# A graph network on one core: the last convolution's loads of x are issued ahead of its stores, and two passes move from VectorE to GpSimd and ScalarE

## The diff under test

SyncE's order in the last convolution changes: in step k it issues the stores of fused group k-2 and plain group k-1, and then the loads of x of fused group k and plain group k+1. GpSimd multiplies the gathered rows of the last convolution by `scale_row`, two groups ahead, in place of VectorE. ScalarE converts the lane mask from uint8 to float32, one group ahead, in place of VectorE. The other convolutions keep their order. (In the kernel before, step k issued the load of x of plain group k+1, the store of plain group k, the load of x of fused group k and the store of fused group k-1, in this order.)

```diff
@@ SyncE, layer(s), step k
-                    if s == LAST and k < PLAIN - 1:
-                        load_x_p(k + 1)
-                    if k < PLAIN - 1:
+                    if s < LAST and k < PLAIN - 1:
                         store_p(m)
-                    if s == LAST and k > 0:
-                        load_x_f(k)
-                    if k > 0:
+                    if s < LAST and k > 0:
                         store_f(n - 1)
+                    if s == LAST:
+                        if k > 1:
+                            store_f(n - 2)
+                        if 0 < k < PLAIN:
+                            store_p(m - 1)
+                        if k > 0:
+                            load_x_f(k)
+                        if k < PLAIN - 1:
+                            load_x_p(k + 1)
                 if s == LAST:
                     load_x_p(PLAIN)
+                    store_f(fused(s, FUSED - 2))
@@ GpSimd
+            def scale_sources(n):
+                pool.wait_ge(got_loaded[n % 3], loads_of(n))
+                nc.gpsimd.tensor_tensor(got[:, n % 3, :, :], got[:, n % 3, :, :],
+                                        scale_row[:, :].unsqueeze(1).to_broadcast([P, QUAD, D]), ALU.mult).then_inc(
+                    got_scaled, 1)
...
                 for k in range(3):
                     collect(fused(s, k))
+                if s == LAST:
+                    pool.wait_ge(bn_row_out, s)
+                    for k in range(2):
+                        scale_sources(fused(s, k))
...
                     if k + 3 < FUSED:
                         collect(fused(s, k + 3))
+                    if s == LAST and k + 2 < FUSED:
+                        scale_sources(fused(s, k + 2))
@@ ScalarE
+            def find_same(n):
+                k = n % FUSED
+                act.wait_ge(f_summed, H * n)
+                nc.scalar.copy(same[:, :, :].rearrange("p c j -> p (c j)"),
+                               same_all[:, k * QUAD:(k + 1) * QUAD, :].rearrange("p c j -> p (c j)")).then_inc(same_made, 1)
...
                 high_p(m)
+                if s == LAST:
+                    find_same(n)
                 activate_p(m)
...
+                    if s == LAST and k + 1 < FUSED:
+                        find_same(n + 1)
                     if k + 1 < FUSED:
                         messages(n + 1)
@@ VectorE
-                find_same(n)
+                if s < LAST:
+                    find_same(n)
...
-                if s > 0:
+                if 0 < s < LAST:
                     dve.wait_ge(bn_row_out, s)
                     scale_sources(n)
...
-                    if s > 0 and k + 1 < FUSED:
+                    if 0 < s < LAST and k + 1 < FUSED:
                         scale_sources(n + 1)
...
-                        find_same(n + 1)
+                        if s < LAST:
+                            find_same(n + 1)
```

## What the kernel has to compute

```python
def conv(x, e, W, b):
    m = relu(x[src] + e)                       # gathered rows of x, one for each edge
    aggr = segment_sum(m, dst, num_segments=N)
    return relu((x + aggr) @ W + b)

init = x
for i in range(4):
    x = conv(x, e, W_conv[i], b_conv[i])
    e = relu(e @ W_edge[i] + b_edge[i])
    x = batch_norm(x, gamma[i], beta[i])       # over all nodes
x = conv(x, e, W_conv[3], b_conv[3])           # the last convolution
x = layernorm(init + (x + init))               # here: 2 * init + conv
x = layernorm(x + relu(x @ W + segment_sum((x @ M)[src], dst, N)))
```

## Where the time went without the edit

| what | before |
|---|---|
| median of 3 runs | 5452.48 us (5451.45 to 5455.38) |
| the profiled execution: time, span | 5455.66 us, 5453.9 us |
| busy over the span: TensorE, VectorE, ScalarE, GpSimd | 84%, 72%, 57%, 41% |
| mean granted TensorE clock over the span | 0.93 |
| stretch 3850 to 4500 us (last convolution): busy TensorE, VectorE, ScalarE, GpSimd | 419.7, 372.4, 314.5, 119.9 of 650 us |
| the same stretch: granted TensorE clock, DMA busy share, moved | 0.80, 0.52, 177 GB/s |
| ScalarE's cast of 128x512 f32 (mean) | 0.62 us |

### Its profile

The page is one execution under the profiler, slowest core; times in us unless marked ns, Lnnn a source line. Parts: engine busy times, 40 slices in busy tenths (PEclk is TensorE's granted clock), DMA queues, the critical chain, the costliest instruction groups (busy, mean ns, idle before and its releaser), DMA issues.

```text
span 5453.9 us, 81419 instructions
## 1 busy us (share of the span) xinstructions
PE 4594.9 (84%) x27711; PEld 3946.8 (72%) x27711; DVE 3900.6 (72%) x8457; ACT 3118.9 (57%) x5092; POOL 2247.6 (41%) x2231
## 2 busy tenths in 40 slices
PE   5358999989999989999999999766666666799997
PEld 2117888878888878888788888655555555688886
DVE  8996766668888878888788888665555555455554
ACT  0206666767777757777677777444444444455454
POOL 0207777756555523232133232211111110577776
PEclk9689999999999999999999999977887877999999
DMA  0107888877777757777677777445545544455553
GB/s 21 47 1 248 305 304 300 305 252 245 259 256 257 257 196 256 256 258 255 209 242 257 255 257 255 171 172 182 177 169 179 183 168 151 156 173 172 173 172 129
DMA packets 360064, 1129.13 MB, mean 207 GB/s; under 512 B 65713, under 2 KB 92050, under 8 KB 359394
## 3 DMA queue, kind: packets, MB, share of 16 engines
q1 hardware_dynamic: 257154, 862.14, 44.9%
q0 software_dynamic: 102496, 261.75, 15.6%
HBM read 655.05 MB, written 468.60 MB: 206 GB/s over the span
## 4 chain that ended last, share of the span: by engine, by line
PE 45%; POOL 20%; DVE 16%; issue 10%; DMA 6%; ACT 4%; SPq 0%; DVEq 0%; POOLq 0%; ACTq 0%
PE ps_c L383 8%; PE ps_c L385 8%; PE ps_c L384 8%; POOL out_nodes L706 7%; PE ps_b L851 7%; PE ps_a L821 7%; POOL got L646 7%; PE ps_d L828 5%; DMA x_in<-x_slots 4%; POOL rows_p L646 3%; POOL rows_f L646 3%; PE ps_b L828 2%; DVE ln_stats L1812 2%; ACT res_p L1210 2%; ACT res_f L1210 1%
## 5 line engine op out<-in xcount | busy, mean ns | idle before, releaser
L646 POOL DMA_INDIRECT got<-nodes,src_row x1000 | 1042.8, 1043 | 2435.2 <-PE ps_b L851 1853.9
L851 PE MATMUL ps_b<-same,got 128*128 128x128 f32 x4800 | 636.4, 290 | 36.1 <-DMA got<-nodes,src_row 16.6
L851 PEld LDWEIGHTS ps_b<-same,got 128*128 128x128 f32 x4800 | 613.5, 207 | 41.3 <-issue 27.1
L1165 ACT ACTIVATE out_f<-ps_c,bias 128x512 f32<-128x512 f32 x500 | 343.9, 689 | 399.0 <-PE ps_c L385 399.0
L821 PE MATMUL ps_a<-ident,rows_f 128*128 128x128 f32 x2400 | 352.3, 295 | 239.1 <-DVE zp_low L1771 239.1
L821 PEld LDWEIGHTS ps_a<-ident,rows_f 128*128 128x128 f32 x2400 | 307.0, 152 | 291.2 <-DVE zp_low L1771 260.9
L1115 ACT ACTIVATE z_f<-ps_a,scale 128x512 f32<-128x512 f32 x500 | 316.5, 684 | 332.6 <-PE ps_a L821 332.6
L1749 DVE TENSOR_TENSOR z_f<-ps_b,z_f 128x512 f32<-128x512 f32 x500 | 331.0, 686 | 170.8 <-PE ps_b L851 170.6
L383 PE MATMUL ps_c<-zf_high,wc_high 128*128 128x512 f32 x1000 | 444.4, 444 | 6.8 <-DVE zf_low L1764 6.8
L1122 ACT CAST zf_high<-z_f 128x512 fp32r<-128x512 f32 x500 | 299.3, 622 | 257.0 <-DVE z_f L1749 256.7
L383 PE MATMUL ps_c<-zp_high,wc_high 128*128 128x512 f32 x980 | 412.8, 421 | 18.3 <-DVE zp_low L1804 14.9
(11 more groups left out here) (343 smaller groups left out, 11706.3 us busy)
## 6 DMA issues: line engine op xcount, KB each, us to landing
nodes<-res_f SPq DMA_DIRECT2D x250, 512.0 KB, 4.3
rows_f<-nodes SPq DMA_DIRECT2D x250, 512.0 KB, 5.6
nodes<-res_p SPq DMA_DIRECT2D x245, 512.0 KB
rows_p<-nodes SPq DMA_DIRECT2D x245, 512.0 KB, 6.1
edge_t<-e_out SPq DMA_DIRECT2D x200, 512.0 KB, 3.3
ein<-edge_t SPq DMA_DIRECT2D x200, 512.0 KB, 5.5
x_in<-x_slots SPq DMA_DIRECT2D x99, 512.0 KB, 4.1
ein<-in_edge SPq DMA_DIRECT2D x50, 512.0 KB, 7.6
```

The costliest lines, as they stand in the source:

```text
L646: nc.gpsimd.indirect_dma_start(out=to, out_offset=None, in_=table, in_offset=bass.IndirectOffsetOnAxis(ap=index, axis=0)).then_inc(done, 16)
L851: last = nc.tensor.matmul(ps_b[:, h, c * P:(c + 1) * P], got[:, n % 3, c, h * P:(h + 1) * P], same[:, c, :], start=True, stop=True)
L1165: nc.scalar.activation(out_f[:, ho, :], ps_c[:, ho, :], ACT.Relu, bias=bias[:, ho:ho + 1]).then_inc(f_active, 1)
```

## A guess before measuring

The prediction took a ring of waits in the last convolution's 24.1 us step as the bound. 4.7 less 0.6 plus 0.9 gave 5.0 us over some 48 steps, 240 us, less a few: 5215 us, 5160 to 5285.

## Timing with the edit

Faster: a run takes 4.6% less time than it did.

The changed kernel takes 5202.62 us (median of 4 runs, 5201.78 to 5204.77), the kernel before beside it 5453.93 us. The ratio is 0.9539, with a 95% interval of 0.9522 to 0.9555: 4.6% or 251 us faster. The profiled execution has a span of 5200.7 us, against 5453.9 us.

What follows compares the result with a forecast made beforehand.

Steps and rivals of the forecast that it cites:

- The wait for x and the next limit: VectorE's 6.75 us idle for the fused group's x: at most 4.7 won, until TensorE returns the plain group's rows.
- ScalarE's conversion in the ring: ScalarE's new mask conversion, ahead of TensorE's turn back of the plain group's rows, takes about 0.6 us of the gain.
- the ring: Last convolution's path through a 24.1 us step: VectorE's row norms, TensorE's turn and message sums, ScalarE's normalizing, stores, x load.
- The moved passes bring nothing: VectorE's scaling (1.21 us) and mask converting (0.42 us) lie outside the ring and save nothing by themselves.
- The clock behind the shorter idle time: TensorE's 1.97 us turn nears 1.18 with 4.8 us less idle; sums gain similarly: up to 1.9 us, 0.9 counted.
- The sum: Gain over the last convolution's loop: 5.0 us a step over some 48 steps, 240 us.
- The first groups late: At the last convolution's start, GpSimd scales the first groups late, losing a few us.
- The way to a slower time: GpSimd's pass over gathered rows exceeds 18 us or holds up VectorE's memory accesses as long; chance of slower 0.03.

## Review

### Why the prediction was right

**The main cause.** The load of x of the fused group stood in SyncE's order behind a store that waits for ScalarE's normalizing of the same step, so VectorE waited about 7 us a step (190.7 us in 27 steps) for data whose slot had long been free (in the step shown its last read began 19 us before the load went out). With that one load issued ahead of the store, and nothing else changed, the kernel took 5152.5 us against 5455.5 us. That gains more than the whole change, with which it took 5202.6 us.

**The wait for x and the next limit: right.** It was forecast that 4.7 of the 6.75 us of one step would be won, up to the moment at which TensorE has turned the plain group's rows back. The piece from the start of that turn back to the plain group's add of x fell from 6.14 to 1.74 us (means of the steps between 3850 and 4250 us), by 4.4. The limit was the one named: the add now starts 0.1 us after the turn back ends. The missing 0.3 us are the turn back itself, whose mean went from 1.36 to 1.66 us.

**ScalarE's conversion in the ring: right in its place, too small in its price.** It was priced at 0.6 us a step, took 0.61 and moved the turn back by 0.52 on the mean. The turn back also became slower: its mean is 1.66 us, and 1.34 with the conversion put back on VectorE. Together that makes 0.8 us a step, and the times say the same: with the conversion put back on VectorE the time fell from 5202.6 to 5164.0 us, 0.8 us for each of 48 steps.

**The moved passes bring nothing: right.** With both passes moved and SyncE's old order kept the time was 5460.2 us, a ratio of 1.0009 (0.9999 to 1.0018). With both put back on VectorE and SyncE's new order kept it was 5155.0 us. So the change's gain of 251 us is about 300 us from the order, less 39 us for the mask on ScalarE and 9 us for GpSimd.

**The clock behind the shorter idle time: right in direction, counted at half.** TensorE's turn of the fused rows and the message sums behind it were expected to run faster with less idle time ahead of them; up to 1.9 us a step were named and 0.9 counted, without a row that says why half. The turn went from 1.95 to 1.09 us on the mean (in the steps shown the granted clock went from 0.50 to 1.00), the mean matmul of the message sums from 359 to 275 ns, and the piece from the turn to ScalarE's first normalizing shrank by 1.75 us. This is the term that was sized worst; the whole 1.9 would have been nearer. That the shorter idle time (5.1 us ahead of the turn before, 0.6 after) keeps the clock up is read from these rows; no run varied it by itself.

**The sum: close, in part by luck.** The forecast's sum for a step was 4.7 less 0.6 plus 0.9, 5.0 us; the steps between 3850 and 4250 us give 4.4 less 0.5 plus 1.75, about 5.6 us, and the whole loop, from its first fused add of x to its last, 5.4 us a step. So the time came out 12 us below the forecast of 5215 us mainly because the clock was counted 0.85 us a step too low. Three smaller misses went the other way and hid part of that: the wait and the conversion gave 0.2 us a step less than forecast, the steps at the loop's start gained less than the later ones, and the loop began later than allowed for.

**The first groups late: right in direction.** "A few" microseconds were allowed; the first messages waited 15.1 us for GpSimd's scaled rows, where VectorE had waited 7.3 us for the gathered ones, and the loop's first fused add came 9.3 us later, 2.1 of them lost before the last convolution began. With SyncE's new order and GpSimd's scaling as the only moved pass the time was 5164.0 us, against 5155.0 with no pass moved.

**The way to a slower time: did not come.** It needed a GpSimd pass of over 18 us; the pass took 2.37 us, inside the 1.3 to 4 us that were worked out from its casts. The Trainium skill, "GPSIMD Engine Reference", section "Elementwise — side-by-side cycle accounting", gives 4497 ns for a two-input add over 2048 float32 elements, about twice VectorE's time; half of that is an estimate of 2.25 us for 1024, and the trace agrees with 2.37 us against VectorE's 1.21.

### What to carry to other kernels

Where one engine issues all transfers in order, ask of each transfer what the one ahead of it waits for: here a load with a free slot, behind a store that waits for work late in the step, cost about 7 us a step, and moving it up by one place was worth more than the whole change. Before moving a pass off a busy engine, look whether that engine idles where the pass stands; if it does, the move gives nothing, and on the engine that takes it over the pass can land in the ring. When a wait is removed, count the gain only to the next arrival, and price the engine that then idles less by its rows at the higher clock. Take such prices from the mean of many steps: the turn back of one step took anything from 1.06 to 1.94 us within one run.

### What the runs showed of the hardware that was not expected

A short stretch of TensorE ran at either clock level behind the same idle time. The turn back of the plain group is eight transposes. Behind 3.33 us of idle time it took 1.06 us in a step of the kernel in which only the load of x is moved, and 1.94 us in a step of the kernel with the new order and GpSimd's scaling:

```profile
4105.47 1.06 PE L828 MATMUL ps_b<-ident,out_p 128*128 128x128 f32 x8 [3.33 <-ACT out_p L1156]
```

```profile
4101.89 1.94 PE L846 MATMUL ps_b<-ident,out_p 128*128 128x128 f32 x8 [3.33 <-ACT out_p L1174]
```

With SyncE's new order and both passes left on VectorE, 23 turn backs between 3850 and 4250 us stood behind 3.30 to 3.34 us and took 1.06 to 1.94 us, at granted clocks from 1.00 (2.4 GHz) to 0.50 (1.2 GHz): some steps in a row at 1.06, a rise to 1.94, then 1.06 again. The changed kernel, with 3.82 to 4.03 us of idle time there, shows the same range, but a mean of 1.66 us instead of 1.27. So the idle time just ahead does not decide a single step, and longer idle time went with more slow steps; what decides the single step is not shown.

A VectorE pass took three times its usual time beside GpSimd's elementwise pass. While GpSimd scaled the first groups, until 3488.04 us, VectorE's two shifts of the edge rows (128x512 float32, one tensor operand in SBUF) took 1.82 us together from 3486.92 us, the first of them 1.42, where they take 0.90 in a later step. Of all 400 of them the median is 479 ns and the longest 1420 ns:

```profile
L1744 DVE TENSOR_SCALAR e_in<-ein,shift x400: 467/479/1420, 1225.2 to 4344.0; 128x512 f32<-128x512 f32 x134
```

The longest such shift takes 1.42 us in each of the three kernels in which GpSimd scales, and 0.65 us in the kernel before and with the new order and both passes on VectorE, where GpSimd scales nothing. In the steady step GpSimd's pass runs beside VectorE's add of x and its statistics, which take 1.22 and 1.40 us there and the same where GpSimd scales nothing. The Trainium skill, "SBUF — State Buffer", section "Who interferes with whom", says that such a VectorE operation can take the port pair shared with GpSimd and that one of the two then blocks for the other's whole instruction; the single shift of 1.42 us agrees with it. That the port was the cause was not tested by itself.
